# A gated cross-attention layer on one core: the fill work of each step in a new order, rounding of h on GpSimd, affine on ScalarE, 24 matmuls in the output projection

## The diff under test

The table has another order: XT and XS are in step 5, K goes before Q, and all of FC is in a step of its own. x is loaded once for the layer norm and once more, later, for the residual; xn has a buffer of its own. ScalarE applies the affine to xt, in four activations. GpSimd rounds h to h_hi as well as making h_lo, and adds the minor part of each pair of heads to ot_lo. The output projection then has 24 matmuls an image in place of 32.

```diff
 FILL = [
-    [("PJ", -2, 0, 0)],
-    [("PJ", -2, 0, 1), ("PJ", -2, 0, 2)],
-    [("PJ", -2, 0, 3)],
-    [("V", 0, 2), ("WO", -1, 0)],
+    [("PJ", -2, 0, 0), ("PJ", -2, 0, 1)],
+    [("PJ", -2, 0, 2), ("LN", 1)],
+    [("V", 0, 2)],
+    [("PJ", -2, 0, 3), ("WO", -1, 0)],
     [("WO", -1, 1)],
-    [("PJ", -2, 1, 0), ("PJ", -2, 1, 1)],
-    [("PJ", -2, 1, 2), ("YT", -1), ("LN", 1)],
-    [("PJ", -2, 1, 3), ("FC", -1, 0), ("FC", -1, 1), ("FC", -1, 2), ("XT", 1), ("XS", 1), ("FC", -1, 3)],
+    [("XT", 1), ("XS", 1), ("PJ", -2, 1, 0)],
+    [("PJ", -2, 1, 1), ("PJ", -2, 1, 2), ("YT", -1)],
+    [("K", 1, 0), ("PJ", -2, 1, 3)],
+    [("FC", -1, 0), ("FC", -1, 1), ("FC", -1, 2), ("FC", -1, 3)],
+    [("K", 1, 1)],
     [("Q", 1, 0)],
-    [("K", 1, 0)],
-    [("K", 1, 1)],
     [("V", 1, 0)],
     [("V", 1, 1)],
     [("K", 1, 2)],
...
+            def row_of(source, b):
+                return source[b] if isinstance(b, int) else source[bass.ds(b, 1)].rearrange("o n d -> (o n) d")
+            def load(b):
+                sp.dma_start(x_in[:, :, :], row_of(x, b).rearrange("(t p) d -> p t d", p=P)).then_inc(x_loaded, 16)
+                sp.dma_start(c_in[0:M, :], row_of(ctx_in, b)).then_inc(x_loaded, 16)
+            def load_residual(b):
+                sp.dma_start(x_res[:, :, :], row_of(x, b).rearrange("(t p) d -> p t d", p=P)).then_inc(x_res_loaded, 16)
...
                     lay_out_q(1)
                 if steady or b >= 2:
                     store(b - 2, 0)
-                if steady or 0 <= b + 1 < B:
-                    if steady or b >= 1:
-                        sp.wait_ge(x_used, tok.due(x_used))
-                    load(b + 1, 1 - parity)
                 if not steady and b == -1:
+                    load(0)
                     with nc.allow_non_contiguous_dma(reason="weights of one element a partition"):
...
                         lay_out_q(g)
+                    load(1)
...
                 if steady or 0 <= b < B - 1:
                     staged()
+                    lay_out_k(0)
+                    staged()
                     lay_out_q(0)
-                    staged()
-                    lay_out_k(0)
+                if steady or 0 <= b < B - 2:
+                    load(b + 2)
+                if steady or 0 <= b < B:
+                    if steady or b >= 1:
+                        sp.wait_ge(x_res_used, tok.due(x_res_used))
+                    load_residual(b)
...
+            def sum_of_minor(c):
+                pool.wait_ge(o_pair_split, tok.due(o_pair_split))
+                nc.gpsimd.tensor_tensor(ot_hl[1][:, c, :], ot_hl[1][:, c, :].bitcast(F32), ot_minor[:, c, :],
+                                        ALU.add).then_inc(o_pair_summed, 1)
...
-                for fill in plan(b, steady):
+                for s, fill in enumerate(plan(b, steady)):
+                    last_head = left_over(b, steady, s)[1]
+                    if last_head is not None and last_head % 2:
+                        sum_of_minor(last_head // 2)
                     for name, rel, args, k in fill:
                         if name == "LN":
-                            layer_norm(b + rel, (parity + rel) % 2)
+                            layer_norm()
                         elif name == "WO":
                             layer_norm_2((parity + rel) % 2, args[0])
                         elif name == "FC":
-                            pool.wait_ge(h_hi_ready, tok.due(h_hi_ready))
+                            pool.wait_ge(h_ready, tok.due(h_ready))
+                            pool.sem_inc(g_free[k], 1)
                             two = slice(2 * args[0], 2 * args[0] + 2)
+                            nc.gpsimd.tensor_copy(h_hl[0][:, two, :], h[:, two, :]).then_inc(pool_self, 1)
+                            pool.wait_ge(*own())
                             nc.gpsimd.tensor_tensor(h_hl[1][:, two, :], h[:, two, :], h_hl[0][:, two, :].bitcast(F32),
                                                     ALU.subtract).then_inc(h_split, 1)
...
                     if last_head is not None:
                         attention_lo(head_output(last_head), o_hi_ready, o_split)
+                        if last_head % 2:
+                            nc.vector.memset(scratch[:, RT + 4:RT + 5], 0.0).then_inc(o_pair_split, 1)
...
                         if name == "LN":
-                            layer_norm_stats(pr)
-                        elif name == "XT":
-                            affine_xt(k)
+                            layer_norm_stats()
...
                         elif name == "PJ":
                             if args[1] == PJ_PARTS - 1:
                                 finish(k, pr, args[0])
-                        elif name == "FC":
-                            dve.wait_ge(h_ready, tok.due(h_ready))
-                            m = 2 * args[0]
-                            nc.vector.tensor_copy(h_hl[0][:, m, :], h[:, m, :]).then_inc(g_free[k], 1)
-                            nc.vector.tensor_copy(h_hl[0][:, m + 1, :], h[:, m + 1, :]).then_inc(h_hi_ready, 1)
...
                                      scale=1.0 if factor is None else factor).then_inc(proj_w_hi, 1)
+            def affine_xt(banks):
+                act.wait_ge(ld_affine, 16 * 4)
+                for t, k in enumerate(banks):
+                    act.wait_ge(g_to_scalar, tok.due(g_to_scalar))
+                    for j, cols in enumerate((slice(0, N), slice(N, KEYS))):
+                        last = nc.scalar.activation(xt[:, t, cols], g_ps[k][:, cols], ACT.Identity,
+                                                    scale=affine_w[:, j, t:t + 1], bias=affine_b[:, j, t:t + 1])
+                last.then_inc(xt_ready, 1)
+                act.wait_ge(xt_ready, tok.due(xt_ready))
+                for k in banks:
+                    act.sem_inc(g_free[k], 1)
...
@@ -761,8 +784,9 @@
                                 last = nc.scalar.activation(h[:, m, :], g_ps[k][:, j * N:(j + 1) * N], ACT.Gelu,
                                                             bias=bfc[:, m:m + 1])
                             last.then_inc(h_ready, 1)
+                        elif name == "XT":
+                            affine_xt(k)
                         elif name == "XS":
-                            act.wait_ge(xt_ready, tok.due(xt_ready))
                             nc.scalar.activation(xt_hl[0][:, :, :], xt[:, :, :], ACT.Copy).then_inc(hi_ready, 1)
...
                     if k in busy:
-                        reader, _ = busy.pop(k)
-                        for other in [o for o in busy if busy[o][0] is reader]:
-                            busy.pop(other)
-                        pe.wait_ge(reader, tok.due(reader))
+                        busy.pop(k)
+                        pe.wait_ge(g_free[k], tok.due(g_free[k]))
...
-            def scores(u):
+            def scores(u, last_row):
                 head, t = divmod(u, RT)
                 if u == STEPS // 2:
-                    wait_for_k(1)
+                    if last_row:
+                        wait_for_k(1)
                     wait_for_q(1)
...
                 name, rel, args, k = item
-                if name in ("Q", "K", "V"):
-                    settle_stages("XT")
-                elif name == "FC":
+                if name == "FC":
                     settle_stages("YT")
...
                 elif name in ("Q", "K"):
+                    if name == "K" and args[0] == 0:
+                        pe.wait_ge(xt_split, tok.due(xt_split))
+                        if not first:
+                            wait_for_k(1)
                     if name == "K" and args[0] == 2:
                         wait_for_k(0)
                     if name == "Q" and args[0] == 1:
...
                 elif name == "WO":
                     if args[0] == 0:
                         pe.wait_ge(o_split, tok.due(o_split))
+                        pe.wait_ge(o_pair_summed, tok.due(o_pair_summed, IT))
                     take(k, name)
                     for c in range(IT):
-                        nc.tensor.matmul(g_ps[k][:, 0:D], ot_minor[:, c, args[0] * P:(args[0] + 1) * P],
-                                         wo_hl[0][:, c, :], start=c == 0, stop=False)
-                    for c in range(IT):
                         last = three_pass(g_ps[k][:, 0:D], pair(ot_hl, slice(0, P), c, slice(args[0] * P, (args[0] + 1) * P)),
-                                          pair(wo_hl, slice(0, P), c, slice(0, D)), start=False, stop=c == IT - 1)
+                                          pair(wo_hl, slice(0, P), c, slice(0, D)), start=c == 0, stop=c == IT - 1)
                     last.then_inc(g_to_vector, 1)
```

More of the change, by code:

```diff
@@ L221, in gated_layer_kernel @@
         qinv = sb("qinv", [P, 2])
-        x_in = sb("x_in", [P, 2, RT, D])
-        c_in = sb("c_in", [P, 2, D])
+        x_in = sb("x_in", [P, RT, D])
+        c_in = sb("c_in", [P, D])
+        x_res = sb("x_res", [P, RT, D])
+        xn = sb("xn", [P, RT, D])
```

(65 more changed lines are left out.)

## The computation

```
for each of 16 images: x is [256, 256], ctx is [77, 256]
lat = layernorm(layernorm(x)) * lat_w + lat_b ;  med = layernorm(ctx) * med_w + med_b
q = lat @ Wq ;  k, v = split([lat; med] @ Wkv)        # 333 keys, 8 heads of 64
o = softmax(8 * q @ k.T) @ v ;  x = x + tanh(g_xattn) * (o @ Wo)
y = layernorm(x)
h = gelu(y @ (fq(W_fc) + 2 B_fc A_fc).T + b_fc)       # 1024 wide; fq: fake quantisation to 8 bits
out = x + tanh(g_ffn) * (h @ (fq(W_proj) + 2 B_proj A_proj).T + b_proj)
```

## Where the time went without the edit

| | before |
|---|---|
| median of 3 runs | 899.68 us (899.6 to 901.95) |
| profiled execution, time / span | 904.1 / 902.2 us |
| TensorE busy (page: PE) | 768.7 us, 85% |
| VectorE (DVE) | 707.6 us, 78% |
| ScalarE (ACT) | 551.4 us, 61% |
| GpSimd (POOL) | 229.2 us, 25% |
| granted TensorE clock, mean | 0.939 |

### Its profile

One profiled execution on the slowest core, in us unless ns is written; L12 is line 12 of the kernel. 1 busy time (PEld: TensorE's weight loads), 2 busy tenths in 40 slices (PEclk: granted clock), 3 DMA queues, 4 the chain that ended last, 5 costly groups with the idle time before them and its releaser, 6 DMA issues.

```text
span 902.2 us, 15780 instructions
## 1 busy us (share of the span) xinstructions
PE 768.7 (85%) x5378; PEld 711.7 (79%) x5378; DVE 707.6 (78%) x1905; ACT 551.4 (61%) x1373; POOL 229.2 (25%) x362
## 2 busy tenths in 40 slices
PE   3577888989888998989898998989898998989776
PEld 3346778979878888978888887978888888979676
DVE  4597887878878888888888887888788888878652
ACT  3233757666755767666675757676675767666632
POOL 2054050222305041231405041231405041231212
PEclk9757989999999999999999999999999999999889
DMA  7601223333231333323141333333141333333000
GB/s 215 163 1 47 69 56 78 99 83 98 50 96 43 82 98 77 98 71 95 43 116 42 90 90 77 98 77 88 42 117 42 83 98 77 100 76 92 7 7 18
DMA packets 71860, 69.88 MB, mean 77 GB/s; under 512 B 10661, under 2 KB 70790, under 8 KB 71830
## 3 DMA queue, kind: packets, MB, share of 16 engines
q1 hardware_dynamic: 71830, 69.49, 30.7%
HBM read 9.82 MB, written 4.19 MB: 16 GB/s over the span
## 4 chain that ended last, share of the span: by engine, by line
DVE 33%; PE 29%; ACT 15%; SPq 9%; issue 7%; DMA 6%; POOL 2%; DVEq 0%; POOLq 0%
PE g_ps L816 6%; ACT probs L754 6%; DVE neg_max L664 6%; PE g_ps L818 5%; SPq L421 5%; PE g_ps L817 5%; DMA k_full<-k_stage 5%; DVE probs L676 4%; ACT h L761 3%; PE pt_ps L848 3%; SPq L412 3%; PE o_ps L862 3%; DVE pt_lo L597 3%; DVE h_hi L696 3%; PE s_ps L840 3%
## 5 line engine op out<-in xcount | busy, mean ns | idle before, releaser
L754 ACT ACTIVATE probs<-s_ps,neg_max 128x333 f32<-128x333 f32 x256 | 138.3, 540 | 133.7 <-DVE neg_max L664 129.6
L777 ACT ACTIVATE pt_hi<-pt_ps 128x384 fp32r<-128x384 f32 x256 | 125.0, 488 | 54.5 <-PE pt_ps L848 54.2
L848 PE MATMUL pt_ps<-ident,probs 128*128 128x128 f32 (+1 forms) x768 | 134.5, 287 | 15.9 <-DVE probs L676 15.8
L664 DVE TENSOR_REDUCE neg_max<-s_ps 128x1 f32<-128x333 f32 x256 | 126.4, 494 | 21.3 <-PE s_ps L840 19.7
L597 DVE TENSOR_TENSOR pt_lo<-pt_ps,pt_hi 128x384 fp32r<-128x384 f32 x256 | 140.2, 547 | 0.7 <-ACT pt_hi L777 0.6
L840 PE MATMUL s_ps<-k_full,q_full 128*128 128x334 f32 x512 | 136.4, 349 | 3.4 <-issue 3.4
L505 POOL TENSOR_SCALAR neg_mean<-moments 128x1 f32<-128x1 f32 x32 | 6.1, 191 | 481.3 <-DVE moments L647 479.2
L848 PEld LDWEIGHTS pt_ps<-ident,probs 128*128 128x128 f32 (+1 forms) x768 | 100.2, 150 | 31.2 <-issue 10.9
L862 PE MATMUL o_ps<-pt_hi,v 128*128 128x256 f32 (+1 forms) x384 | 114.3, 325 | 0.0
L676 DVE TENSOR_SCALAR probs<-probs,inv_sums 128x333 f32<-128x333 f32 x256 | 103.6, 405 | 9.0
L862 PE MATMUL o_ps<-pt_lo,v 128*128 128x256 f32 (+1 forms) x384 | 102.2, 292 | 0.0
(11 more groups left out here) (129 smaller groups left out, 2038.9 us busy)
## 6 DMA issues: line engine op xcount, KB each, us to landing
q_full<-q_stage SPq DMA_DIRECT2D x256, 128.0 KB, 2.5
k_full<-k_stage SPq DMA_DIRECT2D x128, 167.0 KB, 3.1
x_in<-in_x SPq DMA_DIRECT2D x16, 256.0 KB
out<-rows SPq DMA_DIRECT2D x32, 128.0 KB, 1.7
c_in<-in_ctx SPq DMA_DIRECT2D x16, 77.0 KB
rows<-in_L_xattn_Wkv SPq DMA_DIRECT2D x2, 512.0 KB, 5.6
wfc_in<-in_L_ffn_W_fc SPq DMA_DIRECT2D x1, 1024.0 KB, 8.7
wpj_in<-in_L_ffn_W_proj SPq DMA_DIRECT2D x1, 1024.0 KB, 9.6
```

Source lines behind the costliest of these rows:

```text
L664: nc.vector.tensor_reduce(neg_max[:, s % 4:s % 4 + 1], s_ps[s % 2][:, 0:KEYS], AX.X, ALU.max, negate=True).then_inc(max_ready, 1)
L754: nc.scalar.activation(probs[s % 2][:, :], s_ps[s % 2][:, 0:KEYS], ACT.Exp, bias=neg_max[:, s % 4:s % 4 + 1], accum_out=sums[:, s:s + 1]). ...
L777: nc.scalar.activation(hi, source, ACT.Copy).then_inc(pt_hi_ready, 1)
L848: last = nc.tensor.transpose(pt_ps[r][0:KROWS[c], c * P:(c + 1) * P], probs[r][:, c * P:c * P + KROWS[c]], ident[:, :])
```

## A guess before measuring

Floor: TensorE's 44.45 us an image less 1. Terms 3.9 - 1.5 + 2 + 0.4 gave 4.8 us at best; 3.9 was taken over 15 images, 58 us, less 2 at the end: 844 us, range 822 to 870.

## Timing with the edit

Change in run time: +4.0%.

The changed kernel takes 938.51 us (median of 4 runs, 937.12 to 938.58) against 900.82 us for the kernel before on the same chip: ratio 1.0396, 95% interval 1.0357 to 1.0435. It is slower by 4%. The profiled execution spans 935.3 us, with a mean granted clock of 0.931.

The account below looks back on a forecast made before the run.

Parts of the forecast that it names:

- the third of the sum: Output projection: eight matmuls fewer save at most 1.4 us an image, waiting for GpSimd's addition costs about 0.8: minus 0.4 net.
- The sentence on the other side: GpSimd's longer spans slow VectorE, eight times 1.07 us an image, plus 2 us output projection stall: about 940 us; slower: 0.05.
- The FC step: Step holding all of FC: without XT, XS and the casts it falls from 11.4 to about 7.5 us, minus 3.9.
- XT in step 5: Step 5: XT costs some 1.5 us again, as VectorE waits for ScalarE's four affine pieces and the rounding.
- The wait for k: K projection's wait for the layout of k: K staged before Q and earlier saves about 2 us an image.
- The 2 us that the forecast gave back at the end: End of the kernel: the last image's rounding on GpSimd is exposed, costing 2 us.

## Review

### Why the prediction was wrong

The forecast was 844 us, 6% faster: a sum of 4.8 us an image in favour, of which it took 3.9. The kernel is 4% slower, at 938.5 us.

**The main cause** is what the change put in front of the output projection and beside VectorE. The next image's statistics and the low half of v came ahead of the last head's ot_lo on VectorE, and GpSimd's addition came behind it. TensorE then stood 3.0 us in front of the output projection in each image (0.12 to 0.35 before), its clock fell to 0.50 of full speed behind that for some 3 to 6 us, and GpSimd's four additions an image stretched VectorE's scaling of probs from 0.40 to 0.77 us. With the statistics and V put behind that point, and no other edit, the kernel took 889.4 us; with the additions taken back alone, 897.9 us; with both, 864.1 us, 4.4% faster than before. Those two therefore hide the whole gain of the rest of the change. The fall of the clock is part of what they cost, but the kernel before lost nearly as much to it in another place (below).

**The step that failed** is the third of the sum, "the output projection now waits for GpSimd's addition of the last pair, about 0.8: minus 0.4 net". It priced the addition and not what had moved ahead of the operation that it adds to, the statistics and v_lo. (At most 1.4 us for the matmuls saved, less 0.8, is also 0.6 and not 0.4.) The runs take the 3.00 us apart: with V moved the stand was 2.64 us, with the statistics moved as well 1.32, with the additions gone too 0.35. Taken away in this order, V held 0.36 us of it, the statistics 1.32 and the addition 0.97; my 0.8 was near for the addition and left out the rest. Steps 2 to 4, around the output projection, cost 2.06 us more an image than before. That the table moved LN and V by some steps was in the diff; the forecast has no word on either.

**The clock was left out.** The forecast took TensorE's times as fixed. Behind the 3.0 us stand the matmuls started 0.21 us apart instead of 0.12. Twenty idle matmuls laid into the wait brought the clock back to 1.00 and the kernel to 914.3 us, so the lower level costs the changed kernel some 24 us. (In the profiled executions it is 18.7, 916.6 against 935.3; there the first image was 4.4 us longer with the matmuls than without, at a clock of 0.50 from 97.2 to 110.9 us, ahead of the first of them.) The Trainium skill (TensorE: Matmul & The Clock Gate, HAM oscillation) tells of a kernel whose TensorE waits in every round and then starts the next one at the lower clock; this trace agrees, with a granted clock of 0.50 right behind the stand. The rule of that section is on longer gaps; the waits of 1.85 to 3.25 us that are seen here with a fall to 0.50 behind them are shorter, and the measurement decides.

The kernel before pays for its clock as well, and its image shown ahead of the forecast, at 1.00 throughout, is an exception. Of the second to the fifteenth image of its profile only two have no fall, and they take 49.74 and 49.88 us, where the mean of ten is 50.97. In nine images TensorE waits some 1.85 us for xt_lo behind FC, the clock falls to 0.50 within the next 1.6 us, and step 8 takes 4.36 us (3.95 in one) in place of 2.99, of which step 13 gives part back. This is one of them, TensorE's idle time and then the window (granted clock third from the end):

```profile
342.41 0.39 PE L816 MATMUL g_ps<-xt_hi,wq_hi 128*128 128x256 f32 x1 [1.85 <-DVE xt_lo L686]
343.00:346.40 3.40, 3.40 (x19) 3.40 (x18) 1.90 (x6) 2.60 (x5) 1.13 (x1) 0.50 0.00 0
```

The changed kernel has no fall there. So the falls cost up to 1.2 us an image before (an estimate from the two images without one) and 1.3 after: the change moved the fall, and little of the 1.65 us an image that it lost is the clock's.

**GpSimd's contention was seen, and weighed at 5%.** The sentence on the other side had a time of 940 us, by eight delays of 1.07 us on VectorE and a stall of 2 us. The time was right by luck. The terms themselves come to 10.6 us an image, some 158 us over 15 images, which on top of 844 is about 1000 and not 940, and they were not what happened: the eight rounding spans hardly touch the path (with the rounding back on VectorE the kernel took 934.8 us), the four additions delay VectorE by 0.37 us each, and the stall was 3.0. The forecast had read a cast that took 1.35 us beside GpSimd, and its sum has no term for the same contention on what stays on VectorE once the casts are gone. The Trainium skill (SBUF — State Buffer, Who interferes with whom) tells of one port pair that VectorE and GpSimd share as an exclusive lock; the scaling that started at 489.30, with the addition at work from 489.16 to 489.88, ended at 490.07, and 62 of the 63 scalings that overlap an addition end 0.19 us behind it, which fits a wait for the other's end. Not every instruction of GpSimd does this. In the kernel before, 15 scalings lie within one of the layer norm's operations there and keep their 0.40 us; what sets those apart was not tried:

```profile
480.01 0.74 POOL L512 TENSOR_SCALAR rows<-rows,neg_mean,rstd 128x256 f32<-128x256 f32 x1
480.09 0.40 DVE L676 TENSOR_SCALAR probs<-probs,inv_sums 128x333 f32<-128x333 f32 x1
```

**The FC step was about right, and worth less than it seemed.** ScalarE's exp before and behind it were 11.26 us apart and are 7.95 (forecast: 3.9 less, measured 3.3). Before:

```profile
484.97 0.54 ACT L754 ACTIVATE probs<-s_ps,neg_max 128x333 f32<-128x333 f32 x1 [1.26 <-DVE neg_max L664]
...
496.23 0.54 ACT L754 ACTIVATE probs<-s_ps,neg_max 128x333 f32<-128x333 f32 x1
```

As the timeline of the changed kernel shows, both loads of ScalarE's tables and all of gelu still stand between the two:

```profile
454.44 0.54 ACT L777 ACTIVATE probs<-s_ps,neg_max 128x333 f32<-128x333 f32 x1 [1.98 <-DVE neg_max L679]
...
455.09 1.28 ACT L784 ACT_TABLE_LOAD   x1
456.39 2.30 ACT L784 ACTIVATE h<-g_ps,bfc 128x256 f32<-128x256 f32 x6
459.06 0.84 ACT L784 ACTIVATE h<-g_ps,bfc 128x256 f32<-128x256 f32 x2 [0.38 <-PE g_ps L840]
...
461.10 1.28 ACT L777 ACT_TABLE_LOAD   x1
462.39 0.54 ACT L777 ACTIVATE probs<-s_ps,neg_max 128x333 f32<-128x333 f32 x1
```

The next step gave some of it back. Its scores stand behind FC in TensorE's queue and its exp behind the table load, so steps 7 to 9 fell by 2.70 us together. Of that, 0.78 is the mean cost of the fall of the clock in step 8 (3.77 against 2.99), which was no part of the forecast.

**XT in step 5 cost 2.35 us, not 1.5.** VectorE idles 1.88 us for ScalarE's four affine pieces and the rounding, and then does xt_lo:

```profile
497.86 1.62 ACT L764 ACTIVATE xt<-g_ps,affine_b,affine_w 128x256 f32<-128x256 f32 x4
...
499.67 0.76 ACT L790 ACTIVATE xt_hi<-xt 128x668 fp32r<-128x668 f32 x1 [0.19 <-ACT xt L764]
...
500.46 0.86 DVE L701 TENSOR_TENSOR xt_lo<-xt,xt_hi 128x668 fp32r<-128x668 f32 x1 [1.88 <-ACT xt_hi L790]
```

**The wait for k went, and brought half of what was forecast or less**: step 13 fell by 1.05 us, not 2. In two of the ten images the clock of the kernel before fell in that step (4.44 and 4.54 us); without them its mean is 2.83 and the gain 0.72. TensorE's wait there was long enough, 2.10 us, but VectorE was at work through part of it, and its work in the step (k_stage among it) stays:

```profile
508.50 0.42 PE L816 MATMUL g_ps<-xt_hi,wkv_hi 128*128 128x334 f32 x1 [2.10 <-DMA k_full<-k_stage]
```

**The ends.** The 2 us that the forecast gave back at the end were 2.6. The first image was not thought of: it lost 7.3 us. The loads of x and ctx for the second image are issued late there, VectorE waits 2.12 us for them in step 1, and the scale for the quantised weights is computed at 54.7 us of the span instead of 45.8. With the statistics and V in step 3 it comes at 44.7, and that image takes 72.5 us instead of 80.9.

### What to carry to other kernels

In a pipeline whose engines each run in program order, a moved piece of work is to be priced where it lands: list what now stands ahead of the operation that the next stage waits for, on every engine, and add it up. Work given to GpSimd is not free for VectorE; where VectorE's small operations are on the path of each step, a 0.7 us addition can cost 0.4 us there. A long stand of TensorE can be charged twice, once as a wait and once as matmuls at half the clock behind it, so a change of order is checked first at its longest stand, before and after. A window with a clock of 1.00 speaks for its own image alone: look at several before the clock is taken as fixed.

### What was not expected of the hardware

A stand of a given length did not always bring the clock down. With the additions taken back the stands were 2.0 to 2.3 us in all but three images; in the first six images (the first with 2.97 us) the output projection's first sixteen matmuls behind it took 2.6 to 3.5 us, in all later ones 2.0. With V alone moved, stands of 2.64 us were followed by the half clock in 8 images and by the full clock in 5. In the kernel before, the 1.85 us in front of Q were followed by the half clock in nine images of 13. What decides between them was not tried. In the changed kernel two lengths alternate from image to image once it is settled, a stand of 3.24 us with some 6 us at 0.50 behind it and one of 3.00 us with some 3.3.

Twenty matmuls of no use made the kernel 24 us faster. The added work on the array costs nothing that shows in any step, and the clock that it kept is worth 1.3 us an image.
